# Row maxima of a head group turned in two portions, and feed-forward stages written out without a loop

## What was changed

The chunks of a quad are ordered by query half first, the maxima of each half are turned and written by DMA by themselves (`turn_maxima(q, c)`, `maxima(q, c)`), and a unit of a half waits for the rows of that half alone. The causal stages take all units of the first half before any of the second. How far the chunks run ahead of the units is computed from `lead`; by the formula, 44 chunks stand in front of quad 0's first unit in a0 (75 before), and 51 in a1 and b1 (64 before). The rows of the second half of quad 0 are issued on the sync queue behind the fills of a0. Q lies half by half in DRAM and in SBUF, so its loads have runs of 512 elements where they had 1024. The feed-forward stage has no hardware loop, two `py` tiles in turn, and f1 stores each 512 tokens as they are ready; the store stage is gone.

```diff
-    LAST = max(g for g in range(gaps) if sum(before[g:]) >= END_COLUMNS)
...
+    lead = max(sum(cost[:through[0]]) / sum(cost), 1 - done[G * begins[1] - 1]) + margin
+    def gap_at(n):
+        t = (sum(cost[:n]) + cost[n] / 2) / sum(cost) - lead
...
+    def turns_behind(q, n, turn):
+        if q and n == TURN_AFTER - 1:
+            turn(q - 1, 1)
+        if n == through[0] + TURN_AFTER - 1:
+            turn(q, 0)
...
 # sync queue
-                def maxima(q):
+                def maxima(q, c):
                     u = ring(q)
-                    sp.wait_ge(m_ok, nth(number(q)))
+                    sp.wait_ge(m_ok, 2 * q + c + 1)
                     for n, part in enumerate(m_parts):
-                        sp.dma_start(Q[u][mrow + n:mrow + n + 1, :, :], part[:, u, :]).then_inc(m_in, 16)
+                        sp.dma_start(Q[u][mrow + n:mrow + n + 1, c, :, :], part[:, u, c, :]).then_inc(m_in[c], 16)
                 def quad(q):
...
+                    if causal:
+                        maxima(q, 1)
+                    if q + 2 < NQ:
+                        load(q + 2)
+                    if not causal:
+                        maxima(q, 1)
+                    if q + 1 < NQ:
+                        maxima(q + 1, 0)
+                    store(q)
+                    expert(q + 2)
...
-                maxima((0, 0))
+                maxima(0, 0)
                 for dst, src in fills:
                     sp.dma_start(dst, src).then_inc(filled, 16)
...
 # TensorE
                     for n in range(nu):
+                        if n in begins:
+                            pe.wait_ge(m_in[units[n][0]], 16 * PIECES3 * (q + 1))
...
-                for n in range(len(chunks)):
-                    scores1((0, 0), n)
-                turn_maxima((0, 0))
-                pe.wait_ge(qk_in[1], loads_per_quad)
-                for n in range(early):
-                    scores1((0, 1), n)
+                in_front(scores1)
...
 # feed-forward
-        py = ph.psum("py", [P, TPC, D])
+        py = [ph.psum(f"py{u}", [P, TPC, D]) for u in range(2)]
...
+                    for c in range(NCH):
+                        sp.wait_ge(y_out, (c + 1) * E)
+                        ts = slice(c * TPC, (c + 1) * TPC)
+                        sp.dma_start(rows[:, ts, :], X[:, ts, :]).then_inc(stored, 16)
...
-                with pe.Fori(0, NCH // 2) as j:
-                    for k in range(2 * E):
-                        hidden(j, k)
-                        if k >= 2:
-                            down(j, k - 2)
-                    down(j, 2 * E - 2)
-                    down(j, 2 * E - 1)
+                for n in range(N):
+                    hidden(n)
+                    if n >= 2:
+                        down(n - 2)
+                down(N - 2)
+                down(N - 1)
...
-        store(nc, X, out)
```

More of the change, by code:

```diff
@@ L486, in store @@
                         if m < 2:
-                            dst = q_scr[part, quads * b + qg * m:quads * b + qg * (m + 1), :, :, cs]
+                            dst = q_scr[part, quads * b + qg * m:quads * b + qg * (m + 1), u, :, :, :]
                         elif k_rows == P:
@@ L491, in store @@
                             dst = k_scr[part, quads * b:quads * (b + 1), :, :, cs]
-                        sp.dma_start(dst.rearrange("g h p n -> (g h p) n"), t[0:rows, slot(n), :]).then_inc(stored[n], 16)
+                        dst = dst.rearrange("g h p n -> g (h p) n") if m < 2 else dst.rearrange("g h p n -> (g h p) n")
+                        sp.dma_start(dst, t[0:rows, slot(n), :]).then_inc(stored[n], 16)
                 def fetch(i):
@@ L719, in attention @@
     if causal:
-        units = [(0, 0), (0, 1), (0, 2), (1, 0), (1, 4), (0, 3), (1, 1), (1, 5), (1, 6), (1, 7), (1, 2), (1, 3)]
+        units = [(0, 0), (0, 1), (0, 2), (0, 3), (1, 0), (1, 4), (1, 1), (1, 5), (1, 6), (1, 7), (1, 2), (1, 3)]
     else:
         units = [(c, kt) for c in range(2) for kt in range(ST)]
-    chunks = [(h, qt, kc) for h in range(4) for qt in range(ST) for kc in range(2)
+    chunks = [(h, qt, kc) for c in range(2) for h in range(4) for qt in range(c * TPC, (c + 1) * TPC) for kc in range(2)
               if not causal or kc * CH < (qt + 1) * P]
+    N = len(chunks)
+    through = [sum(qt < TPC for _, qt, _ in chunks), N]
+    begins = [next(n for n, (c, _) in enumerate(units) if c == half) for half in range(2)]
     nu = len(units)
@@ L729, in attention @@
     LAG = 2
-    n1 = len(chunks) + 1
+    n1 = N + 2
     G = 5
@@ L759, in attention, with in_gap, in_front @@
     gaps = G * nu
-    LAST = max(g for g in range(gaps) if sum(before[g:]) >= END_COLUMNS)
[L761 to L785, removed]
+    cost = [width(n) + 64 for n in range(N)]
+    done = [sum(parts[:g + 1]) / sum(parts) for g in range(gaps)]
+    margin = END_COLUMNS / sum(before)
+    lead = max(sum(cost[:through[0]]) / sum(cost), 1 - done[G * begins[1] - 1]) + margin
+    def gap_at(n):
+        t = (sum(cost[:n]) + cost[n] / 2) / sum(cost) - lead
+        return next(g for g in range(gaps) if done[g] + 1e-9 >= t - math.floor(t)) + gaps * math.floor(t)
+    gap_of = [gap_at(n) for n in range(N)]
+    def in_gap(q, g, chunk):
+        for d in range(3):
+            for n in range(N):
+                if q + d < NQ and gap_of[n] + d * gaps == g:
+                    chunk(q + d, n)
+    def in_front(chunk):
+        for q in range(3):
+            for n in range(N):
+                if gap_of[n] + q * gaps < 0:
+                    chunk(q, n)
+    def turns_behind(q, n, turn):
[3 more added lines that the diff above has]
+            turn(q, 0)
+        if q == NQ - 1 and n == N - 1:
+            turn(q, 1)
     with Phase(nc, name) as ph:
-        Q = [first[0]] + [ph.sb(f"Q{u}", [P, 4, S], BF16) for u in range(1, R)]
+        Q = [first[0]] + [ph.sb(f"Q{u}", [P, 2, 4, CH], BF16) for u in range(1, R)]
         K = [first[1]] + [ph.sb(f"K{u}", [P, kh, S], BF16) for u in range(1, R)]
@@ L795, in attention @@
         PR = ph.sb("PR", [P, 4, 4, CH])
[L796 to L799, removed]
+        mxp = ph.sb("mxp", [P, R, 2, 4, TPC, 2])
+        nmax = ph.sb("nmax", [P, 2, 4 * TPC])
+        m_rest = ph.sb("m_rest", [4 * TPC, P])
+        m_parts = [ph.sb(f"m{n}", [4 * TPC, R, 2, P], BF16) for n in range(PIECES3)]
         OT = ph.sb("OT", [P, 2, CH])
@@ L812, in attention @@
         rows_set = ph.sem("rows_set")
-        cleared, m_in, vs_in, mxp_set = (ph.sem(n) for n in ("cleared", "m_in", "vs_in", "mxp_set"))
+        cleared, vs_in, mxp_set = (ph.sem(n) for n in ("cleared", "vs_in", "mxp_set"))
+        m_in = [ph.sem(f"m_in{c}") for c in range(2)]
         went = ph.sem("went")
@@ L821, in attention, with step_of_turn @@
         loads_per_quad = 16 * QUAD_LOADS
-        def number(q):
-            j, r = q
-            return R * j + r
         def ring(q):
-            return q[1] % R
-        def nxt(q, by=1):
-            return q[0], q[1] + by
+            return q % R
         def step1(q, n):
[L839 to L859, removed]
-        def bank2(q, n, h):
[L862 to L873, removed]
+            return q * n1 - (q > 0) + n + (q > 0 and n >= TURN_AFTER) + (n >= through[0] + TURN_AFTER)
+        def step_of_turn(q, c):
+            if c == 0:
+                return step1(q, through[0] + TURN_AFTER - 1) + 1
+            if q == NQ - 1:
+                return step1(q, N - 1) + 1 + (through[0] + TURN_AFTER == N)
+            return step1(q + 1, TURN_AFTER - 1) + 1
+        def bank2(q, n, h):
+            return (4 * nu * q + 4 * n + h) % RING
         with nc.Block() as block:
@@ L878, in load @@
                 def load(q):
-                    u, i = ring(q), number(q)
-                    for dst, src in quad_rows(Q[u], K[u], q_scr, k_scr, i, dh):
+                    u = ring(q)
+                    if q >= R:
+                        sp.wait_ge(s2_full, 4 * nu * (q - R + 1))
+                    else:
+                        sp.wait_ge(rows_set, 2 * q)
+                    for dst, src in quad_rows(Q[u], K[u], q_scr, k_scr, q, dh):
                         sp.dma_start(dst, src).then_inc(qk_in[u], 16)
-                def maxima(q):
+                def maxima(q, c):
                     u = ring(q)
-                    sp.wait_ge(m_ok, nth(number(q)))
+                    sp.wait_ge(m_ok, 2 * q + c + 1)
                     for n, part in enumerate(m_parts):
-                        sp.dma_start(Q[u][mrow + n:mrow + n + 1, :, :], part[:, u, :]).then_inc(m_in, 16)
+                        sp.dma_start(Q[u][mrow + n:mrow + n + 1, c, :, :], part[:, u, c, :]).then_inc(m_in[c], 16)
                 def quad(q):
[L891 to L901, removed]
+                    if causal:
[8 more added lines that the diff above has]
+                    expert(q + 2)
                 def expert(e):
@@ L921, in _ @@
                 expert(1)
-                maxima((0, 0))
+                maxima(0, 0)
```

(157 more changed lines are left out.)

261 lines of the change are left out of this document (64 added, 197 removed).

## What the kernel has to compute

```python
# a0: 16 heads of 16, full;  a1: 16 heads of 16, causal;  b1: 32 query heads of 8 on 8 key heads, causal
A = softmax(where(mask, (Q @ K.T) * scale, -inf), axis=-1)
x = x + merge_heads(A @ V) @ Wo + bo
# f0, f1
hidden = fwht(silu(x @ W1.T) * (x @ W3.T))        # fwht is folded into W2 ahead of the stage
x = x + hidden @ W2.T
```

## Baseline

| | |
|---|---|
| median of 3 runs | 2519.74 us (2518.78 to 2524.6) |
| profiled execution | 2521.32 us, span 2519.6 us, mean granted TensorE clock 0.913 |
| TensorE busy | 2163.4 us (86%), 13236 matmuls |
| VectorE busy | 1684.8 us (67%) |
| ScalarE busy | 1329.8 us (53%) |
| DMA | 157.36 MB, mean 62 GB/s |
| transposition of 128x128 f32 on TensorE (L1030) | mean 274 ns |
| windows 200 to 500 us (a0) | TensorE 99.6% busy, VectorE 90 to 91%, ScalarE 74% |
| windows 1900 to 2200 us (b1) | TensorE 97% busy, VectorE 82 to 83%, ScalarE 70% |

### Its profile

The page is one execution under the profiler, slowest core; times in us unless marked ns, Lnnn a source line. Parts: engine busy times, 40 slices in busy tenths (PEclk is TensorE's granted clock), DMA queues, the critical chain, the costliest instruction groups (busy, mean ns, idle before and its releaser), DMA issues. The chain is left out here.

```text
span 2519.6 us, 40505 instructions
## 1 busy us (share of the span) xinstructions
PE 2163.4 (86%) x13236; PEld 1255.7 (50%) x13236; DVE 1684.8 (67%) x4564; ACT 1329.8 (53%) x2768; POOL 371.4 (15%) x416
## 2 busy tenths in 40 slices
PE   3779999988983897993789997997899999999797
PEld 2422333327882776892533334786433333333686
DVE  4489999927555544655588874556788888883655
ACT  2626777775552333562536675334276676676332
POOL 2340101003323100423120003201100000000400
PEclk7758999998995998996879998998699999999899
DMA  2255534215441002552544420101211000000100
GB/s 86 67 104 157 78 56 96 48 71 202 144 138 49 1 0 103 192 152 79 128 52 53 53 28 22 32 0 33 66 19 18 17 18 17 18 15 1 51 1 33
DMA packets 114583, 157.36 MB, mean 62 GB/s; under 512 B 25672, under 2 KB 87624, under 8 KB 113000
## 3 DMA queue, kind: packets, MB, share of 16 engines
q1 hardware_dynamic: 108248, 138.18, 22.6%
q0 software_dynamic: 6144, 16.79, 2.1%
HBM read 101.86 MB, written 57.49 MB: 63 GB/s over the span
## 5 line engine op out<-in xcount | busy, mean ns | idle before, releaser
L1092 ACT ACTIVATE a_at_PR<-a_at_s 128x512 f32<-128x512 f32 (+3 forms) x896 | 439.0, 555 | 209.7 <-PE a_at_s L1004 159.1
L1117 DVE TENSOR_REDUCE a_at_mxp<-a_at_s 128x1 f32<-128x512 f32 x640 | 405.0, 683 | 42.5 <-PE a_at_s L989 40.9
L1092 ACT ACTIVATE b_at_PR<-b_at_s 128x512 f32<-128x512 f32 (+3 forms) x768 | 342.9, 490 | 145.1 <-PE b_at_s L1008 99.6
L1114 DVE CUSTOM_DVE_ANT_0 b_at_junk<-b_at_s,b_at_mask 128x128 bf16<-128x128 f32 (+3 forms) x512 | 237.9, 486 | 51.8 <-PE b_at_s L989 36.0
L1023 PE MATMUL a_at_o<-a_at_PR,a_at_VS 128*32 128x512 f32 (+3 forms) x1792 | 218.2, 559 | 0.1
L989 PE MATMUL a_at_s<-a_at_K,a_at_Q 99*128 99x512 bf16 (+1 forms) x560 | 203.8, 374 | 6.2 <-DVE a_at_mxp L1114 3.5
L1117 DVE TENSOR_REDUCE b_at_mxp<-b_at_s 128x1 f32<-128x512 f32 x256 | 175.8, 687 | 29.1 <-PE b_at_s L989 28.0
L1004 PE MATMUL a_at_s<-a_at_Q,a_at_K 99*128 99x512 bf16 (+3 forms) x560 | 189.0, 357 | 5.3 <-ACT a_at_PR L1092 5.1
L1023 PE MATMUL b_at_o<-b_at_PR,b_at_VS 128*32 128x512 f32 (+3 forms) x1536 | 163.6, 498 | 0.1
L989 PE MATMUL b_at_s<-b_at_K,b_at_Q 99*128 99x512 bf16 (+1 forms) x480 | 153.1, 339 | 9.8 <-DVE b_at_mxp L1114 6.2
L989 PE MATMUL a_at_s<-a_K,a_Q 99*128 99x512 bf16 (+1 forms) x336 | 137.1, 427 | 17.2 <-PEq L64 11.3
(11 more groups left out here) (355 smaller groups left out, 4982.9 us busy)
## 6 DMA issues: line engine op xcount, KB each, us to landing
m_xb<-xs SPq DMA_DIRECT2D x92, 128.0 KB
ys<-m_ysb SPq DMA_DIRECT2D x92, 128.0 KB, 1.7
cuts<-a_at_w_cut SPq DMA_DIRECT2D x9, 1232.0 KB, 5.4
m_whi<-cuts SPq DMA_DIRECT2D x18, 616.0 KB, 14.5
m_wlo<-cuts SPq DMA_DIRECT2D x18, 616.0 KB, 15.5
a_at_Q<-q SPq DMA_DIRECT2D x60, 128.0 KB
a_at_K<-k SPq DMA_DIRECT2D x60, 128.0 KB
q<-a_p_q SPq DMA_DIRECT2D x48, 128.0 KB, 1.8
```

What stands on the lines that cost most here:

```text
L1092: act.activation(PR[:, n % 4, h, q0:CH], s2[:, bank2(q, n, h), q0:CH], ACT.Exp, scale=scale).then_inc(p_ready, 1)
L1114: dve.tensor_tensor_reduce(junk[:, bank, 0:cols], s1[:, bank, 0:cols], mask[:, CH - cols:CH], 1.0, NEG, ALU.add, ALU.max, to).then_inc(s1_ ...
L1117: dve.tensor_reduce(to, s1[:, bank, 0:cols], AX.X, ALU.max).then_inc(s1_free, 1)
```

## Forecast, written ahead of the run

TensorE was taken to bound the heads stages, VectorE their starts. Terms -19 + 5 - 7 + 7 + 8 - 15 - 7 = -28 us gave 2491 us, 8 times in 10 within 2472 to 2507 us.

## Timing with the edit

Slower: a run takes 4.2% more time than it did.

The changed kernel takes 2629.1 us (median of 4 runs, 2626.3 to 2630.8) against 2521.8 us for the kernel before on the same chip: a ratio of 1.0425, 95% interval [1.0407, 1.0443]. It is 107 us slower where 28 us less were forecast.

The account below looks back on a forecast made before the run.

Parts of the forecast that it names:

- The starts: Fewer chunks before the first unit of each attention stage: 19 us less in a0, 6 us less each in a1 and b1.
- The give-back at the ends: Chunks moved from the starts return in a0's last two quads, 5 us more; some 2.5 us each in a1, b1.
- The cost per quad: Attention, all 32 quads: one more transposition (274 ns) and four more small VectorE operations each, about 7 us lost.
- The rows behind the fills: In a0, quad 0's second-portion rows queue behind the fills while TensorE wants them: 8 us lost.
- The feed-forward stages: In f0 and f1, waits of 11.3 and 7.3 us at loop seam and single output tile mostly go: 15 us less.
- The store at the end: Final 2048 KB store, 7.5 us to land behind a barrier: only a quarter stays at the end, 7 us saved.
- The other side: Second portions' rows land 1.5 us late mid-quad in all 32 quads: 48 us more, about 2540 us; slower had chance 0.04.

## Review

### Why the prediction was wrong

The forecast was 28 us less (2491 us, 2472 to 2507); measured are 107 us more. The main cause is a line that the forecast never looked at: the store of Q's pieces to DRAM.

- **The step left out: the store of Q.** The change keeps Q half by half in DRAM, so the destination of a store is 2 groups (4 in b1) of rows that don't merge into one dimension. The forecast took the layout for a matter of the loads and gave the projection stages no term at all. With such stores alone in flight the DMA share is 0.14 of 16 engines at 48 GB/s with two groups, and 0.27 at 89 GB/s with four: about as many engines as groups, at 22 to 24 GB/s each. The issue of a store in a0 and a1 holds SyncE 2.44 us instead of 0.43 (medians). The barrier at the stage's end waits for all stores, so the projection stages grew by 20.8, 48.6 and 16.2 us, 86 us in all. Put into the kernel before by itself, this store took the kernel to 2606.3 us, 84 us more, with every other stage within 0.9 us of before; with the store of before put back into the changed kernel, 2546.9 us were measured, 82 us less. That is most of the miss and not all of it: without this store the change would still have been 24 us slower, where 28 us less were forecast, and the terms below are the rest.
- **The starts: right in kind, a little too large.** Forecast were 19 us less for a0 and 6 us for each causal stage. From the barrier to ScalarE's first exponential a0 went from 48.0 to 32.7 us (15.3 less), a1 from 36.8 to 31.9 and b1 from 36.5 to 29.7 us (4.9 and 6.8 less).
- **The give-back at the ends: about right.** A quad is a group of four heads, and its time here runs from its first exponential to that of the next quad. The last two quads of a0 were to grow by 5 us and grew by 6.2 (45.1 to 47.2 and 38.6 to 42.7 us). In a1 and b1 2.5 us each were set; the last quad but one grew from 29.6 to 34.5 and 34.3 us, some 3.4 us more than a steady quad of these stages, and the last one didn't grow.
- **The cost per quad: the term of the sum within attention that was most mis-sized.** 7 us were set for all 32 quads, one transposition and four small operations each; the transpositions alone come to 8.8 us (32 x 274 ns). Steady quads of a0 grew from 46.6 to 47.2 us and causal ones from 31.9 to 33.3; with about 5 and 20 steady quads that makes some 31 us. Of the 1.4 us of a causal quad the transposition is 0.27, and 0.8 is TensorE waiting longer on VectorE's maxima. With the units of the causal stages put back into the old order a quad took 32.9 us; with three of the four small operations of the second turn left out it stayed at 33.3. What makes VectorE's maxima late isn't settled; the candidate is that all masked, narrow chunks of a quad's first half (a chunk is a block of scores of which VectorE takes the row maxima) now follow each other, and no run changed that alone.
- **The rows behind the fills: the mechanism as forecast, half the size.** The rows of maxima of the second portion of a0's first quad queue behind ten DMAs that fill another stage's scratch; 8 us were set for that. a0's first quad grew from 46.1 to 63.1 us, TensorE waiting 14.2 us for these rows, with the clock at 0.50 at the end of it. SyncE issued them 5 us after they were ready, and they took another 12.4 us (median) to land. With the fills behind the rows, and each store of Q issued as one DMA per group, that quad took 50.0 us and the kernel 2583.9 us, where it took 62.7 and 2593.5 us with the fills ahead of them.
- **The feed-forward stages: a wait misread.** 15 us were set for waits of 11.3 and 7.3 us at the loop's seam and the single output tile; f0 became 5.7 us shorter and f1, which now ends with a store, 3.1 us. The 7.3 us were no waits of the loop: they stood in front of the first matmul of each stage (3.7 and 3.6 us), and 3.1 us of each are still there. The 11.3 us, waits for the single output tile at the end of each iteration of the loop, are gone.
- **The store at the end: right in kind.** 7 us were set. The store stage of 8.4 us went, and the last quarter of the store now lies in f1, which gained 2.6 us less than f0; by these numbers some 6 us were saved.
- **The other side.** The way to slower that the forecast named, second portions late in all 32 quads, didn't come: TensorE waits on such rows in one place only, a0's first quad. The way that came wasn't among the rivals.

### What to carry to other kernels

When a layout changes, read every DMA that touches it, the writers as well as the readers, for what its outermost dimension becomes: bytes, runs and number of DMAs can all stay the same and the rate still fall: here from 233 to 48 GB/s in stretches of stores. A DMA share that sits at a small constant fraction (2.2 of 16 engines here) while the issues of one queue grow from 0.43 to 2.44 us is its mark in a profile. Splitting such a DMA into one per group is no free repair: with four groups the issues alone came to 40 us in a stage that had taken 36.0 us. A layout in which groups and rows merge was one here: with it the three projection stages took 96.3, 49.6 and 36.4 us again.

### What the runs showed that had not been expected

- A store of 128 KB with an outermost dimension of 2 moved at 48 GB/s, with 4 at 89 GB/s; in the kernel before, stores of 128 KB over 128 rows reached 233 GB/s at a share of 0.70.
- Loads of Q by twelve DMAs a quad in place of six, in the same runs of 1 KB, changed no steady quad of a0 (47.2 us in both).
- The four waits per feed-forward stage at a single output tile came in pairs, at the end of each loop iteration, 1.4 us each; with two tiles in turn and no loop they were gone.
- A stall of 14 us in the middle of a busy stage also cost clock: between 230 and 240 us of the changed kernel TensorE did nothing, and the granted clock was 0.50 there (the level of 1.2 GHz), 0.76 in the ten microseconds behind, after 1.00 at 210 to 220 us.

```profile
210.00:220.00 10.00, 9.99 (x59) 3.08 (x55) 8.86 (x16) 7.00 (x15) 0.00 (x0) 1.00 0.85 292
...
230.00:240.00 10.00, 0.00 (x0) 0.00 (x0) 0.00 (x0) 0.00 (x0) 0.00 (x0) 0.50 0.50 62
240.00:250.00 10.00, 9.81 (x45) 2.51 (x46) 5.75 (x9) 5.83 (x11) 0.00 (x0) 0.76 0.01 2
```
